# Two inputs in one early transfer, norm constants in a power of their own, the last graph's residual like the others', and new orders on every engine

### What is the reference?

```python
def _L0_gnn_ref(x, mask, ...):                 # conv + message passing + GRU
    h = relu(_bn(_conv1d(xc, conv1_w, 0)))      # 1 tap
    h = _bn(_conv1d(h, conv2_w, 8))             # 17 taps
    x_conv = relu(h + xc)
    s = x @ w_se.T + b_se
    A = exp(-(sq[n] + sq[m] - 2 * s @ s.T)) * mask
    x_nmp = A @ relu(x @ w_msg.T + b_msg)
    gi = concat([x_conv, x_nmp]) @ w_ih.T + b_ih
    gh = x @ w_hh.T + b_hh
    r, z = sigmoid(gi_r + gh_r), sigmoid(gi_z + gh_z)
    return (1 - z) * tanh(gi_n + r * gh_n) + z * x

def _L1_gnn_ref(x, adj, W_a, bias):            # attention
    Xp = x @ W_a
    A = Xp @ Xp.T
    A = A / (mag * mag.T)                      # mag: norm of each row of A
    e = leaky(A)                               # slope -0.2
    att = softmax(where(adj > 0, e, -9e15))
    return elu(att @ x + bias)

h = max(layernorm(x), 0);  x = x + _L0_gnn_ref(h, adj, ...)      # x: (32, 256, 128)
h = max(layernorm(x), 0);  x = x + _L1_gnn_ref(h, adj, ...)      # adj: (32, 256, 256)
```

### What was edited?

- `x2` and `x3` come in one transfer, second on SyncE's queue, ahead of the second weights and all taps; before, they were two transfers behind the taps. Their statistics, their epsilon addition and their power are taken early, the latter two as one instruction for both graphs.
- The batch norms' power is an instruction of its own (`norm_power`), behind graph 1's, and the scales are made after `xn1_(1)` and the statistics of graphs 2 and 3.
- `LATE` is empty: graph 3 goes through `gruT_`, `residual1`, `stats2`, `xn2_` and `h2T_` as the others do. The helpers of the other way are no longer called.
- `warm` is called with 9 instead of 13, and all of GpSimd's fills but the identity's come after the first powers.
- The orders of ScalarE, VectorE and TensorE are new. On TensorE all four graphs' `hT_`, `conv1` and `messages` come before the first convolution, the z gate comes ahead of the r gate for graphs 0 and 1, and `xp(0)` and the first scores come after all gates of graph 3. `gate_hn` has banks of its own, a gate's last part signals wherever the order puts it, and `hb_sum` and the rounding of the messages are taken graph by graph on either engine. The PSUM banks are dealt anew.

Cut to its core (the rest of the diff is the same kind of reordering, with the bank table):

```diff
@@ -10,7 +10,7 @@
 PAIRS = B_CORE // G
 NT = N // P
 T = G * NT
-LATE = (3,)
+LATE = ()
 JOINT = (3,)
 C = G * N
 TAPS = 17
@@ -22,7 +22,7 @@
 SUM_PARTS = ((0, 3), (3, 5), (5, 7), (7, 9))
 ODD_PARTS, EVEN_PARTS = ((0, 4), (4, 8)), ((0, 5), (5, 9))
 HH, HL, LH = range(3)
-X_PARTS = (1, 1, 1, 1)
+X_GROUPS = ((0,), (1,), (2, 3))
 S = 3
 SE = D + S
 SE_EVEN = SE + SE % 2
...
-
             def store(b):
                 sp.wait_ge(y_done[b], NT)
-                sp.dma_start(out[b], y_out[b][:, :, :]).then_inc(stored[b], 16)
-
-            sp.dma_start(x_in[0][:, :, :], x[0]).then_inc(x_loaded[0], 16)
+                sp.dma_start(out[b], y_out[b][:, :, :]).then_inc(stored, 16)
+
+            sp.dma_start(x_in[0], x0).then_inc(x_loaded[0], 16)
+            sp.dma_start(x_all[:, 2:4, :, :], x23).then_inc(x_loaded[2], 16)
             sp.dma_start(mids[:, :], mid).then_inc(mid_loaded, 16)
             sp.dma_start(c2_w[:, LOADS[0][0]:LOADS[0][1], :], w_taps0).then_inc(taps_loaded[0], 16)
             sp.dma_start(c2_w[:, LOADS[1][0]:LOADS[1][1], :], w_taps1).then_inc(taps_loaded[1], 16)
             sp.dma_start(c2_w[:, LOADS[2][0]:LOADS[2][1], :], w_taps2).then_inc(taps_loaded[2], 16)
             sp.dma_start(c2_w[:, LOADS[3][0]:LOADS[3][1], :], w_taps3).then_inc(taps_loaded[3], 16)
-            load_x(2)
-            load_x(3)
             sp.dma_start(adjT[0][:, :, :], adj_t[0]).then_inc(adjT_loaded[0], 16)
             sp.dma_start(g_w[:, :, :], w_gates).then_inc(gate_loaded, 16)
             sp.dma_start(adjT[1][:, :, :], adj_t[1]).then_inc(adjT_loaded[1], 16)
...
@@ -367,32 +368,33 @@
             sp.dma_start(att_b[:, :], att_in.broadcast_to([P, D])).then_inc(att_loaded, 16)
             for b in range(B_CORE):
                 store(b)
-            for b in range(B_CORE):
-                sp.wait_ge(stored[b], 16)
+            sp.wait_ge(stored, 16 * B_CORE)
 
         @block.gpsimd
         def _(pool):
-            def rstd1_(b):
-                pool.wait_ge(mv1_done, b + 1)
+            def rstd1_(n):
+                of = slice(X_GROUPS[n][0], X_GROUPS[n][-1] + 1)
+                pool.wait_ge(mv1_done, X_GROUPS[n][-1] + 1)
                 pool.wait_ge(eps_made, 1)
-                pool.tensor_tensor(var1[b][:, 0:NT], mv1[b][:, :, 1], eps[:, :], ALU.add).then_inc(var1_done, 1)
-                pool.wait_ge(var1_done, b + 1)
+                pool.tensor_tensor(var1[:, of, :], mv1[:, of, :, 1], eps[:, of, :], ALU.add).then_inc(var1_done, 1)
+                pool.wait_ge(var1_done, n + 1)
                 pool.wait_ge(half_made, 1)
-                if b == NORMS_WITH:
-                    pool.wait_ge(bn_step, 1)
-                width = NT + 2 if b == NORMS_WITH else NT
-                pool.tensor_tensor(rstd1[b][:, 0:width], var1[b][:, 0:width], half[:, 0:width],
-                                   ALU.pow).then_inc(rstd1_done, 1)
+                pool.tensor_tensor(rstd1[:, of, :], var1[:, of, :], half[:, of, :], ALU.pow).then_inc(rstd1_done, 1)
+
+            def norm_power():
+                pool.wait_ge(bn_step, 1)
+                pool.wait_ge(half_made, 1)
+                pool.tensor_tensor(bn_r[:, :], bn_v[:, :], half[:, 0, :], ALU.pow).then_inc(bn_step, 1)
 
             def rstd2_(b):
                 pool.wait_ge(mv2_done, b + 1)
-                pool.tensor_tensor(var2[b][:, :], mv2[b][:, :, 1], eps[:, :], ALU.add).then_inc(var2_done, 1)
+                pool.tensor_tensor(var2[b][:, :], mv2[b][:, :, 1], eps[:, 0, :], ALU.add).then_inc(var2_done, 1)
                 pool.wait_ge(var2_done, b + 1)
-                pool.tensor_tensor(rstd2[b][:, :], var2[b][:, :], half[:, 0:NT], ALU.pow).then_inc(rstd2_done, 1)
+                pool.tensor_tensor(rstd2[b][:, :], var2[b][:, :], half[:, 0, :], ALU.pow).then_inc(rstd2_done, 1)
 
             def imag_(b):
                 pool.wait_ge(mag2_done, NT * (b + 1))
-                pool.tensor_tensor(imag[b][:, :], mag2[b][:, :], half[:, 0:NT], ALU.pow).then_inc(imag_done, 1)
+                pool.tensor_tensor(imag[b][:, :], mag2[b][:, :], half[:, 0, :], ALU.pow).then_inc(imag_done, 1)
 
             def gate_consts():
...
-            last.then_inc(dist_zero, 1)
-            pool.wait_ge(dist_zero, 1)
-            for k in range(PAIRS):
-                pool.memset(lr[k][:, :, 1, LR - 4:LR - 2], -0.5)
-                last = pool.memset(lr[k][:, :, 0, LR - 2:LR], -0.5)
-            last.then_inc(dist_consts, 1)
-            dist_pads(0)
-            dist_pads(1)
+            identity()
             rstd1_(0)
             rstd1_(1)
+            norm_power()
             rstd1_(2)
+            conv_pads()
+            dist_constants()
+            dist_pads()
             gate_consts()
-            rstd1_(3)
-            late_constants()
             rstd2_(0)
             rstd2_(1)
+            rstd2_(2)
             imag_(0)
-            rstd2_(2)
+            rstd2_(3)
             imag_(1)
-            rstd2_(3)
             imag_(2)
             imag_(3)
 
...
 
         @block.vector
         def _(dve):
-            def moments1(b):
-                dve.wait_ge(x_loaded[b], X_PARTS[b] * 16)
+            def stats1(b):
+                dve.wait_ge(x_loaded[min(b, len(X_GROUPS) - 1)], 16)
                 for t in range(NT):
                     last = dve.bn_stats(stat1[b][:, t, :], x_in[b][:, t, :])
                 last.then_inc(stat1_done, 1)
+
+            def aggregates1(b):
                 dve.wait_ge(stat1_done, b + 1)
                 for t in range(NT):
-                    last = dve.bn_aggr(mv1[b][:, t, :], stat1[b][:, t, :])
+                    last = dve.bn_aggr(mv1[:, b, t, :], stat1[b][:, t, :])
                 last.then_inc(mv1_done, 1)
 
             def xn1_(b):
-                dve.wait_ge(rstd1_done, b + 1)
-                for t in range(NT):
-                    last = dve.tensor_scalar(xn1[b][:, t, :], x_in[b][:, t, :], mv1[b][:, t, 0:1],
-                                             rstd1[b][:, t:t + 1], ALU.subtract, ALU.mult)
+                dve.wait_ge(rstd1_done, min(b, len(X_GROUPS) - 1) + 1)
+                for t in range(NT):
+                    last = dve.tensor_scalar(xn1[b][:, t, :], x_in[b][:, t, :], mv1[:, b, t, 0:1],
+                                             rstd1[:, b, t:t + 1], ALU.subtract, ALU.mult)
                 last.then_inc(xn1_done, 1)
 
             norm = {v: vecs[:, n:n + BN2_G + 1:BN2_G] for v, n in (("g", BN1_G), ("b", BN1_B), ("m", BN1_M), ("v", BN1_V))}
 
             def norm_vars():
                 dve.wait_ge(small_loaded, 16)
-                dve.tensor_scalar(var1[NORMS_WITH][:, NT:NT + 2], norm["v"], 1.0, BN_EPS,
-                                  ALU.mult, ALU.add).then_inc(bn_step, 1)
-
-            def norm_consts():
-                dve.wait_ge(rstd1_done, NORMS_WITH + 1)
-                dve.tensor_tensor(bn_s[:, :], rstd1[NORMS_WITH][:, NT:NT + 2], norm["g"], ALU.mult).then_inc(bn_step, 1)
+                dve.tensor_scalar(bn_v[:, :], norm["v"], 1.0, BN_EPS, ALU.mult, ALU.add).then_inc(bn_step, 1)
+
+            def norm_scales():
                 dve.wait_ge(bn_step, 2)
+                dve.tensor_tensor(bn_s[:, :], bn_r[:, :], norm["g"], ALU.mult).then_inc(bn_step, 1)
...
             dve.memset(bias_ones[:, :].bitcast(fp32), 1.0).then_inc(ones_made, 1)
-            moments1(0)
-            moments1(1)
+            stats1(0)
+            aggregates1(0)
+            stats1(1)
+            aggregates1(1)
             norm_vars()
             xn1_(0)
+            stats1(2)
+            stats1(3)
+            aggregates1(2)
+            aggregates1(3)
+            bias_high()
             xn1_(1)
-            norm_consts()
-            split_bias()
-            h_rounded(dve, 0)
+            bias_low()
+            norm_scales()
+            norm_means()
+            norm_shifts()
+            xn1_(2)
+            xn1_(3)
+            h_rounded(dve, 1)
+            emb_(0)
+            h_cols(dve, 2)
+            h_rest(dve, 0)
+            c1_d(dve, 0)
+            d_hi(dve, 0)
+            emb_(1)
+            d_lo(dve, 0)
+            tap_sums(3)
+            tap_sums(2)
             tap_sums(0)
-            sums_rounded(dve, 0)
-            c1_d(dve, 0)
+            tap_sums(1)
...
@@ -1260,183 +1309,183 @@
                 last.then_inc(pv_mm, 1)
 
             pe.wait_ge(ident_made, 1)
-            warm(13, 0)
+            warm(9, 0)
             hT_(0)
-            pe.wait_ge(hT_done[0], 1)
+            conv1(0)
             hT_(1)
-            conv1(0)
+            messages(0)
             conv1(1)
-            messages(0)
+            hT_(2)
             messages(1)
-            conv2_common(0, 0, HH)
+            pe.wait_ge(c1_done, 1)
+            hT_(3)
+            conv1(2)
+            messages(2)
+            pe.wait_ge(c1_hi_done, 2)
+            messages(3)
+            conv1(3)
+            pe.wait_ge(msg_done[0], 1)
+            conv2_odd(0, 0, HH, first=True)
```

(279 more changed lines are left out.)

534 lines of the change are left out of this document (235 added, 299 removed).

### What did one profiled run look like?

How to read it: one execution, slowest core, us unless ns; L and a number is a source line. 1 busy time by engine, 2 the same in 40 slices (tenths; PEclk the granted TensorE clock), 3 DMA queues, 4 the chain that set the end, 5 groups by cost and what they waited for, 6 DMA issues and landing times.

```text
span 73.1 us, 1642 instructions; the slowest of 8 cores (72.3 to 73.1 us)
## 1 busy us (share of the span) xinstructions
PE 64.9 (89%) x468; PEld 60.3 (82%) x468; DVE 58.6 (80%) x217; ACT 45.1 (62%) x130; POOL 17.2 (23%) x58
## 2 busy tenths in 40 slices
PE   1996498999989999999999999999999999889800
PEld 1994287999879999999999999999999889658600
DVE  0163779989999999959294999897989899999950
ACT  0600399535889948256508353269839899999920
POOL 5995100192730000000000600401122643300000
PEclk9999999999999999999999999999999999999999
DMA  0998999898100000000000000000000000000223
GB/s 7 260 157 268 287 333 317 283 336 266 50 4 0 0 0 4 0 9 0 0 0 0 0 0 9 0 0 0 0 0 4 0 0 9 0 0 0 88 85 114
DMA packets 2888, 5.29 MB, mean 72 GB/s; under 512 B 320, under 2 KB 1728, under 8 KB 2880
## 3 DMA queue, kind: packets, MB, share of 16 engines
q1 hardware_dynamic: 2592, 4.99, 23.2%
q10 hardware_dynamic: 288, 0.20, 0.9%
HBM read 4.66 MB, written 0.52 MB: 71 GB/s over the span
## 4 chain that ended last, share of the span: by engine, by line
PE 68%; DVE 10%; DMA 7%; issue 5%; ACT 3%; POOL 1%; ACTq 1%; DVEq 1%; POOLq 0%
PE bank L1097 24%; DMA smalls<-small_dram 7%; PE bank L1041 6%; PE bank L1039 6%; PE bank L1040 6%; PE bank L1237 5%; PE bank L1090 5%; PE bank L1233 2%; PE bank L1082 2%; POOL rstd L384 1%; PE bank L1050 1%; PE bank L1056 1%; DVE msg L303 1%; DVE xn L868 1%; DVE edge L849 1%
## 5 line engine op out<-in xcount | busy, mean ns | idle before, releaser
L389 POOL TENSOR_TENSOR var<-mv,eps 128x2 f32<-128x2 f32 x4 | 0.9, 218 | 27.2 <-DVE mv L816 27.2
L1045 PE MATMUL bank<-ident 128*128 128x128 f32 x26 | 4.8, 367 | 1.5 <-POOL ident L423 1.5
L1045 PEld LDWEIGHTS bank<-ident 128*128 128x128 f32 x26 | 4.6, 279 | 1.5 <-POOL ident L423 1.5
L1258 PE MATMUL bank<-r_t,raw 128*128 128x128 f32 x32 | 5.3, 292 | 0.3 <-ACT raw L218 0.3
L1097 PE MATMUL bank<-cv_hi,c_wl 128*128 128x256 f32 x34 | 5.4, 289 | 0.0
L1097 PE MATMUL bank<-cv_hi,c_wh 128*128 128x256 f32 x34 | 5.3, 285 | 0.0
L395 POOL TENSOR_TENSOR imag<-mag,half 128x2 f32<-128x2 f32 x4 | 3.1, 775 | 8.9 <-ACT adjT L530 8.9
L1097 PE MATMUL bank<-cv_lo,c_wh 128*128 128x256 f32 x34 | 5.1, 288 | 0.0
L1258 PEld LDWEIGHTS bank<-r_t,raw 128*128 128x128 f32 x32 | 4.1, 190 | 1.1 <-ACT raw L218 0.9
L221 ACT ACTIVATE hT<-bank 128x256 f32<-128x256 f32 x4 | 1.5, 385 | 5.6 <-PE bank L1050 5.5
L1097 PEld LDWEIGHTS bank<-cv_hi,c_wl 128*128 128x128 f32 x34 | 4.6, 189 | 0.1
(11 more groups left out here) (180 smaller groups left out, 230.5 us busy)
## 6 DMA issues: line engine op xcount, KB each, us to landing
adjT<-adj_t_dram SPq DMA_DIRECT2D x2, 512.0 KB, 9.2
adj_in<-adj_dram SPq DMA_DIRECT2D x2, 512.0 KB, 11.9
raw<-w_taps_dram SPq DMA_DIRECT2D x3, 256.0 KB, 6.6
g_w<-w_gates_dram SPq DMA_DIRECT2D x1, 576.0 KB, 9.9
out_dram<-msg SPq DMA_DIRECT2D x4, 128.0 KB, 2.0
x_in<-x_dram SPq DMA_DIRECT2D x3, 128.0 KB, 6.8
raw<-w_taps_dram SPq DMA_DIRECT2D x1, 320.0 KB, 6.0
mids<-mid_dram SPq DMA_DIRECT2D x1, 196.0 KB, 4.6
```

Source lines behind the costliest of these rows:

```text
L1045: pe.matmul(bank[:, n, 0:P], ident[:, :], ident[:, :], start=True, stop=True)
L1258: last = pe.matmul(bank[:, BANK_PV[NT * b + t], 0:D], probT[b][:, m, t * P:(t + 1) * P], h2b[b][:, m, :], start=(m == 0), stop=(m == NT - 1))
```

### How long did it take before?

| | |
|---|---|
| median of 3 runs | 75.75 us (75.08 to 76.87) |
| profiled execution, span of the slowest core | 73.1 us (all cores 72.3 to 73.1) |
| busy: PE, PEld, DVE, ACT, POOL | 64.9, 60.3, 58.6, 45.1, 17.2 us |
| granted TensorE clock, the slowest core | 1.000 |

### Did it help?

Slower: a run takes 2.2% more time than it did.

The changed kernel took 77.06 us (median of 4 runs, 76.60 to 77.85), the kernel before, run beside it, 76.31 us. The ratio is 1.022, with a 95% interval of 1.012 to 1.032: slower, by about 1.7 us, where the interval does not tell whether by more than 2%. (The two medians hold disturbed runs, which the ratio leaves out.) Forecast was a small gain.

The account below looks back on a forecast made before the run. TensorE was taken to bound the kernel from about 12 to 60 us. Minus 0.5 at the front, minus 0.8 of the 2.4 shed, plus 0.7 at the tail: about minus 0.6, 75.1 us, range 73.4 to 77.1.

Parts of the forecast that it names:

- the front: Stretch up to the first 17-tap product, moved from 11 to about 13.5 us: a gain of 0 to 1 us, summed as 0.5.
- full in the middle: TensorE bounds the kernel from about 12 to 60 us; before, it was busy 9.80 of 10 us from 20 to 30.
- The first scaling of graph 0's scores: VectorE's start on attention, behind all gates of graph 3: estimated at about 57 us, where it was 52.57.
- shed work: TensorE sheds about 2.4 us between graph 3's gates and its scores; 0.8 of it counted as gain.
- tail: Last stretch, VectorE and ScalarE work fed by the scores: VectorE's queue ends 0 to 1 us later, summed as plus 0.7.
- strongest way to a loss: VectorE falls behind with the weight splits, attention queue starts 2 us late in full, ending at 77.5 us; slower overall 0.20.
- The rival that fell: From the experiments: later attention and graph 3's longer chain cost the time; 1.015 to 1.025 with both undone; no chance given.
- The rival about the queue: From the experiments: early large transfer delays the small vectors; moved back, ratio falls to about 1.010; no chance given.

### Why was the prediction wrong?

**The cause.** The change was forecast to gain 0.6 us and lost 1.7. It moved GpSimd's fills of pads and distance operands behind the first powers, and shortened TensorE's warm-up from 13 calls to 9. With both put back as they were, and everything else of the change kept, the kernel ran at 0.989 of the time before (0.982 to 0.995) against 1.022 for the change as made. Each put back alone left it at 1.017. So once the other one is out of the way, either costs 2.8%. These two together, ahead of the first product of the 17-tap convolution, are the cause of the slowdown.

**How the fills act.** VectorE's normalizations of graphs 2 and 3 ran at the same time as GpSimd's fills. One such instruction takes 340 to 348 ns in the kernel before, and up to 2,119 ns in the changed one. Four took 3.21 us on the slowest core, and 1.11 with the fills put back. That the fills cause it is shown: with them moved away, and nothing else, the longest of these four on the same core took 343 ns. The Trainium skill says, on the page "SBUF — State Buffer" in the section "Who interferes with whom", that VectorE and GpSimd share a pair of ports which the instruction that issues first has for its whole length, and that `tensor_scalar` can be of the kind that takes it. The trace agrees in that the normalizations are tensor_scalar instructions, and on the slowest core the four together, 10.80 to 14.01 us, last as long as the fills beside them, 10.66 to 13.86. There one of them waited through four fills of 0.52 us in a row, and not for one alone. On core 4 of the same execution VectorE came in between: the two last normalizations took 735 and 553 ns, and two of the large fills 0.67 us.

**How the warm-up acts.** Before, the warm-up filled TensorE until 6.3 us on the slowest core, and its matmuls went from 421 to 274 ns at about 5. After 9 calls TensorE stood idle on the slowest core from 5.72 to 8.34 us, and its clock was at the lower level of 1.2 GHz from about 9.7 to 13 us. On two further cores matmuls did not speed up before 11 and 13 us at all. A 128x128 transpose took 421 ns instead of 273, in a stretch that the new order had filled with the front work of all four graphs. With the fills put back but 9 calls, the first 17-tap product came at 12.5 and 12.8 us on the two cores that kept the upper level, and at 13.9 to 15.6 on the six that did not. With 13 calls the clock stayed at the upper level on seven of eight cores; on the eighth it fell later, after TensorE had worked only 0.87 us of 2 beside the fills. "TensorE: Matmul & The Clock Gate" of the Trainium skill, in its part on the clock gate, has it that "the default state is throttled, and activity releases the throttle", and the rise at about 5 us under the warm-up agrees.

**Why one alone gained so little.** The time is that of the slowest of eight cores. In the profiled executions the first 17-tap product came at 14.9 us in the mean of the cores, at 14.0 with the fills put back, 14.5 with the warm-up, and 12.9 with both. The latest core went from 16.6 only to 15.6 and 15.9, and to 13.4 with both. So each alone helped most cores, and on some core the other still held the front back.

**The step that failed: the front.** The prediction put it at a gain of about 0.5 us: 3 us of work moved ahead of the first 17-tap product, the norm shifts 1 us later, and the product at about 13.5 instead of 11. The product came at 14.1 to 16.6 us. The size of the moved work was right: the stretch from the product to the end of graph 3's gates fell from 43.1 to 38.8 us, about 1.5 of it (an estimate from TensorE's rows: a projection and two score products of up to 0.44 us each, a transpose of 0.22) by attention work that went behind the gates, so the front took over 2.8. From the product to the last VectorE instruction it was 59.4 us before and 56.8 after, 2.6 less, so the product could start at 13.6 on the slowest core before any time is lost. All cores of the changed kernel lie beyond that, and none of those with fills and warm-up put back (12.5 to 13.4). There the norm shifts also came 1.0 us later in the mean of the cores, and the front gained about what was forecast. In the changed kernel they came 1.5 us later in the mean and 2.2 on the slowest core, where the small vectors came late too. What the front's 0.5 us took for granted, without saying so, was a VectorE that nothing holds up and a TensorE at its upper level. It named neither the moved fills nor the shorter warm-up, though both stand in the diff.

**The steps that held.** TensorE did stay full in the middle, 10.00 of 10 us from 20 to 30, and VectorE had 9.51 there. The first scaling of graph 0's scores was put at 57 us, behind a product at 13.5. It came 43.2 us behind the product on the slowest core, which from 13.5 would be 56.7; as the product was late, it was at 57.3 to 59.8. For shed work and tail together the prediction had minus 0.8 plus 0.7, about nothing. Measured from the end of graph 3's gates to the last VectorE instruction it was 16.35 us before and 18.0 after, of which about 1.5 is the moved attention work: about plus 0.1. Its total of minus 0.6 us is near the minus 0.9 that the kernel gave with fills and warm-up put back. Its strongest way to a loss was that VectorE falls behind with the weight splits and the attention queue starts 2 us late. The queue did start late, at 59.8 us on the slowest core instead of 57, but all of that lay ahead of the first 17-tap product: from there to the end of graph 3's gates every core took the same 38.8 us, so VectorE fell no further behind. That its 77.5 us lies near the measured 77.06 is luck.

**The rival that fell.** That the later attention and graph 3's longer chain cost the time would have kept the kernel with fills and warm-up put back above 1.015; it was 0.989 with the same tail. But that part is not free by itself: graph 3's residual like the others', put alone into the kernel before with its old orders, took 78.51 us against 75.05, as TensorE and VectorE each waited 1.6 us in one place for it. In the changed kernel's new orders of the tail no such loss shows.

**The rival about the queue.** The joint transfer of inputs 2 and 3 was moved one place back, behind the second weights. The small vectors were then there at 6.1 us at the latest instead of 7.6, and the kernel still took 1.026 of the time before; but the statistics of graphs 2 and 3 waited longer, so this run alone does not clear the queue. Cores that took up the small vectors at the same time, between 6.0 and 6.6 us, had their first 17-tap product at 14.3 to 15.3 us in the changed kernel and at 12.9 to 13.4 with fills and warm-up put back. Late vectors may have added up to 1.25 us on the one slowest core of the profiled execution. Why they came so late there stays open.

### What carries over to other kernels?

Cheap set-up work has a right place too: fills that had ended before VectorE's first normalization made one of its tensor_scalar instructions up to 1.8 us longer once they ran beside them. Look at what each moved instruction will run beside, on every engine, before carrying its duration over.

When work is pulled forward into the start of a kernel, look at TensorE's clock there, and test such parts together: two causes that hold the same stretch can each hide the other, and putting back one alone moved the slowest core's time by no more than 0.5% here. Where the slowest core sets the time, read the mean of the cores too: it showed both.

### What did the runs show of the hardware?

The page's clock row can read 1.00 where TensorE is slow. On core 0 of the changed kernel the stretch from 8 to 14 us is printed as 1.00, yet its transposes took the time of the lower level; the row is of that stretch:

```profile
L1089 PE MATMUL bank<-ident,xn x4: 421/421/421, 9.2 to 11.8; 128*128 128x128 f32 x4
```

The duration of a known matmul is the better witness at the start of a kernel. On core 5 of the kernel before it shows that all 26 warm-up matmuls, until 7.4 us, ran at the lower level; the second transpose behind them took 273 ns. The front also made the cores differ: their spans were within 0.8 us of each other before, 2.4 us apart after, and within 0.7 us with fills and warm-up put back.
